# Attention steps behind a unit's own two instructions in a post-norm transformer layer

## The chip, the cores and the metric

The kernel runs on one core of one Trainium2 chip. The metric is device time in microseconds (us) from launch to end. All arithmetic is in fp32: a matrix product is made of three products of "high" and "low" parts (fp32r), high x high, high x low and low x high, so every operand is split into a rounded copy and the rest.

## The reference, cut to what matters

The input is 8 sequences of 512 tokens with 128 channels. Per sequence there are two sublayers, each followed by a layer norm.

```python
# attention without softmax, 16 heads of 8 channels
q, k, v = split(x @ qkv_w.T + qkv_b)
k, v = layernorm(k), layernorm(v)              # per head
kv = einsum('bhqd,bhqe->bhde', k, v) / Q * temperature + attn_bias
att = einsum('bhqd,bhde->bhqe', q, kv) + x
x = layernorm(x + gelu(att @ p1_w.T + p1_b) @ p2_w.T + p2_b + x)
# mixture of experts: 64 routed experts of 64, 6 picked in 4 of 8 groups, and a shared one of 128
h = silu(x @ eg_w) * (x @ eu_w)
x = layernorm(x + shared(x) + sum(comb[e] * (h[e] @ ed_w[e])))
```

Every expert is computed for every token, and multiplied by a weight that is zero where it wasn't picked.

## The kernel before, in words

All weights are held in the chip's on-chip memory (SBUF), channels on the 128 partitions. For one input the expert part is 33 units: unit 0 is the shared expert, each of the others two routed experts side by side. A pass (`batch`) takes one input through its 33 units, and between them, written out by hand, the attention of the next input. Pass 0 is unrolled, passes 1 to 6 run in a loop of two passes a turn, and pass 7 is unrolled and has no attention.

The work of one unit, by engine: TensorE makes the gate and the up product (`gate_up`, three 512-column matmuls each, L331 to L333). ScalarE applies silu (L587). VectorE multiplies it by the up product (`product`, L887). GpSimd multiplies the result by the token's expert weight (`scale`, L806). ScalarE makes the high part (`hidden_hi`, L597) two units later, VectorE the low part (`hidden_lo`, L902) three units later, and TensorE the down product (`down`) five units later, added up in one accumulator, `y_ps`. Units 0 and 18 use two of the banks that the attention otherwise uses (A[0] and A[1]); the others take turns on two pairs.

Each engine runs its own list in order and waits on semaphores. A step of the attention has a place: a unit's number and one of three positions. AHEAD is ahead of the unit's first instruction on that engine, AMID between its two (VectorE: product and hidden_lo; ScalarE: silu and hidden_hi; TensorE: gate_up and down), BEHIND after both. Where several steps share a place, they run in the order of the function `between`.

```python
def batch(b, side, first, last):          # VectorE
    for step in range(NS):
        between(b, side, first, last, (step, AHEAD))
        product(b, side, first, step)
        ...
        between(b, side, first, last, (step, AMID))
        ...
            hidden_lo(b, side, step - LO_LAG)
        ...
        between(b, side, first, last, (step, BEHIND))
```

The attention's steps, in order. `split_x` (ScalarE) and `rest_x` (VectorE, L910, writes x_lo) split the input. `kv_proj` (TensorE, L386) projects keys and values into A[0] and A[1]; it waits for x_lo and for product(0), which reads those banks. `add_bias`, `square_kv`, `sum_squares` and eleven root steps follow: the reciprocal root by Newton's method, steps 0 to 10, each a dependent VectorE instruction on 128 columns (`rsqrt`, L942 to L953; the table `KV_ROOTS` says which stand where). `normalise_kv` (VectorE), `split_kn` (ScalarE) and `rest_kn` (the first half on GpSimd, L809, the second on VectorE, L988) give the parts of k and v. `k_t_v` (TensorE, L405) makes k'v. `scale_ktv` (VectorE, L994 to L1004) and `add_ktv` (four additions of 128 columns, L1010 to L1020) make kvm, `split_kvm` (ScalarE, L651) and `rest_kvm` (VectorE, L1024) split it into kvm_hi and kvm_lo. `attend` (TensorE, ahead of unit 16's down product) needs both and q's parts. `add_x` (VectorE, L1029), `split_att` (ScalarE, L655) and `rest_att` (VectorE, L1033, writes att_lo) lead to `project_1` (TensorE, behind unit 18), `gelu` (ScalarE, L659), `split_ffn` (VectorE, L1038) and `project_2`. The first norm's squares (`square_cen`) and its eleven root steps, on 8 columns, stand in units 22 to 24 (`LN_ROOTS`); `norm_1`, `turn_xn`, `split_xn` and `rest_xn` give the next pass's input, and units 28 to 32 hold the choice of experts. `take_y`, `turn_y` (TensorE) and `square_y` (ScalarE) belong to the second norm of the input before. TensorE's own places are the same in both kernels.

Of the kernel before, what the change touches and what calls it, by code (L numbers as in the profile page):

```python
# [6 lines left out]
def post_ln_block(  # L7
# [56 lines left out]
    with ctx:  # L64
# [189 lines left out]
        def kn_part(t, part):  # L254
# [7 lines left out]
        AHEAD, AMID, BEHIND = range(3)  # L262
# [7 lines left out]
            PE_AT, turn_weights=(2, AMID), kv_proj_0=(2, AMID), q_proj=(3, BEHIND))  # L270
        ACT_AT = dict(
            split_x=(0, AHEAD), take_weights=(1, AMID), take_y=(4, BEHIND),
            square_kv_0=(2, BEHIND), square_kv_1=(3, BEHIND), split_q=(4, AMID),
            split_kn_0=(10, BEHIND), split_kn_1=(11, BEHIND), square_y=(15, AMID),
            split_kvm=(14, BEHIND), split_att=(16, BEHIND), gelu=(18, AMID), take_cen=(22, AHEAD),
            square_cen=(22, AMID), norm_1=(25, AMID), split_xn=(26, AMID), norm_2=(28, AHEAD),
            tanh=(29, AHEAD))
        POOL_AT = dict(
            rest_kn=(10, BEHIND))
        DVE_AT = dict(  # L280
            rest_x=(0, AMID), add_bias_0=(1, BEHIND), add_bias_1=(3, AHEAD),
            sum_squares_0=(3, BEHIND), sum_squares_1=(4, BEHIND), normalise_kv_0=(8, BEHIND),
            normalise_kv_1=(10, AMID), rest_kn=(11, BEHIND), rest_q=(12, AHEAD),
            scale_ktv=(13, BEHIND), add_ktv=(13, BEHIND), rest_kvm=(14, AMID), add_x=(16, AMID),
            rest_att=(16, BEHIND), split_ffn=(18, BEHIND), rest_xn=(27, AHEAD),
            scores=(28, BEHIND), pick_groups=(29, BEHIND), mask_scores=(29, BEHIND),
            pick_experts=(30, BEHIND), find_experts=(31, BEHIND), weigh=(32, AHEAD))

        KV_ROOTS = {(5, AMID): (0, 0), (5, BEHIND): (1, 2), (6, AHEAD): (3, 3), (6, AMID): (4, 4),
                    (6, BEHIND): (5, 5), (7, AMID): (6, 6), (7, BEHIND): (7, 7),  # L290
                    (8, AHEAD): (8, 8), (8, AMID): (9, 9), (8, BEHIND): (10, 10)}
        LN_ROOTS = {(22, AMID): (0, 0), (22, BEHIND): (1, 3), (23, AMID): (4, 5),
                    (23, BEHIND): (6, 6), (24, AHEAD): (7, 9), (24, AMID): (10, 10)}


        @block.sync
# [579 lines left out]
        def _(dve):  # L876
# [48 lines left out]
            def sum_squares(n, half):  # L925
                dve.wait_ge(s["ksq"], 2 * n + half + 1)
                t = slice(2 * half, 2 * half + 2)
                dve.tensor_reduce(ssq[:, 4 * half * NH:4 * (half + 1) * NH],
                                  kv_sq[:, t, :].rearrange("p t (g d) -> p (t g) d", d=HD),
                                  AX.X, ALU.add).then_inc(s["ksum"], 1)  # L930
# [30 lines left out]
            def kv_rstds(n, begin, end):  # L961

                if begin == 0:
                    dve.wait_ge(s["ksum"], 2 * n + 2)
                rsqrt(2 * n, KV, HD, A[0], kv_rs, begin, end)

            def ln_rstds(n, first, last, begin, end):


                if begin == 0 and not last:  # L970
                    dve.wait_ge(s["csq"], n + 1)
                if begin == 0 and not first:
                    dve.wait_ge(s["zsq"], n - 1)
                c = LN1 if first else LN2 if last else LNS
                ln_rsqrt(2 * n if last else 2 * n + 1, c, A[2], begin, end)
# [149 lines left out]
            def between(b, side, first, last, here):  # L1125
                n = b + 1
                if here in LN_ROOTS:
                    ln_rstds(n, first, last, *LN_ROOTS[here])
                if last:
# [9 lines left out]
                if DVE_AT["sum_squares_1"] == here:  # L1139
                    sum_squares(n, 1)  # L1140
                if here in KV_ROOTS:
                    kv_rstds(n, *KV_ROOTS[here])
                if DVE_AT["normalise_kv_0"] == here:
# [219 lines left out]
```

## Time and profile before

| | us |
|---|---|
| time, median of 3 runs | 711.94 |
| lowest, highest run | 711.88, 711.96 |
| profiled execution, time | 713.85 |
| its span, first to last instruction | 712.1 |
| TensorE busy | 673.6 (95%) |
| VectorE busy | 619.9 (87%) |
| GpSimd busy | 457.5 (64%) |
| ScalarE busy | 424.6 (60%) |
| mean granted TensorE clock | 0.983 |

A profile shows one execution. In a row of the order of time, the first number is the start in us from the span's start, the second the duration; what stands in square brackets is the engine's idle time just before and the instruction that ended it. PE is TensorE, DVE VectorE, ACT ScalarE, POOL GpSimd. An instruction that waits for a port or a turn after it was issued shows a longer duration, not idle time. Matmuls overlap in the records: their pitch is read from start to start.

### The profile page before, as it was taken

The numbers are of one execution on the slowest core, as the hardware profiler recorded it, in microseconds if no ns is written. First come the engines' busy times: TensorE is split into PE (matmuls) and PEld (weight loads), VectorE is DVE, ScalarE is ACT, GpSimd is POOL, SyncE is SP. The second block draws the span as 40 slices with busy tenths as digits, with TensorE's granted clock in tenths as the row PEclk, the third lists the DMA queues.
The fourth block names the chain that finished last, engine by engine and source line by source line (L and its number), as shares of the span: only waits on it lengthen the run. The fifth ranks groups of instructions, "written<-read, shape, count | busy, mean of one in ns | idle before, by whom it ended". The sixth has DMA issues, their size and how long they took to land.

```text
span 712.1 us, 11325 instructions
## 1 busy us (share of the span) xinstructions
PE 673.6 (95%) x3049; PEld 543.5 (76%) x3049; DVE 619.9 (87%) x1253; ACT 424.6 (60%) x867; POOL 457.5 (64%) x287
## 2 busy tenths in 40 slices
PE   7797999999999999989999999999999999999995
PEld 6576788777887778876887778877788768888883
DVE  5887999889888998879988898879988899895684
ACT  4355557565765567645775557655676547755653
POOL 4646677557765576646675567655766577667772
PEclk8998999999999999999999999999999999999999
DMA  5420000000000000100001000100000000000000
GB/s 214 132 87 1 0 16 1 1 1 1 0 31 1 0 1 1 31 0 0 0 1 29 0 0 0 30 2 0 1 0 30 0 0 0 15 1 1 0 16 15
DMA packets 7156, 11.88 MB, mean 17 GB/s; under 512 B 576, under 2 KB 4672, under 8 KB 7104
## 3 DMA queue, kind: packets, MB, share of 16 engines
q1 hardware_dynamic: 6816, 11.04, 4.6%
q14 instruction: 39, 0.32, 0.1%
q10 hardware_dynamic: 288, 0.30, 0.1%
q8 instruction: 13, 0.21, 0.1%
HBM read 9.25 MB, written 2.10 MB: 16 GB/s over the span
## 4 chain that ended last, share of the span: by engine, by line
PE 59%; POOL 15%; issue 13%; DVE 9%; ACT 2%; DMA 1%; DVEq 0%; POOLq 0%; SPq 0%; ACTq 0%
POOL work L806 15%; PE y_ps L331 6%; PE y_ps L333 6%; PE y_ps L332 6%; PE gate_ps L331 5%; PE gate_ps L332 5%; PE up_ps L331 5%; PE gate_ps L333 5%; PE up_ps L333 5%; PE up_ps L332 5%; PE a_ps L331 1%; PE a_ps L333 1%; PE a_ps L332 1%; DVE hid_lo L902 1%; DVE work L887 1%
## 5 line engine op out<-in xcount | busy, mean ns | idle before, releaser
L806 POOL TENSOR_TENSOR work<-work,comb 128x512 f32<-128x512 f32 x255 | 412.4, 1628 | 215.4 <-DVE work L887 211.3
L902 DVE TENSOR_TENSOR hid_lo<-work,hid_hi 128x512 fp32r<-128x512 f32 x264 | 255.9, 970 | 0.0
L587 ACT ACTIVATE work<-gate_ps 128x512 f32<-128x512 f32 x248 | 149.2, 602 | 154.1 <-PE gate_ps L333 153.2
L887 DVE TENSOR_TENSOR work<-work,up_ps 128x512 f32<-128x512 f32 x248 | 169.1, 682 | 47.4 <-ACT work L587 27.9
L597 ACT CAST hid_hi<-work 128x512 fp32r<-128x512 f32 x264 | 163.6, 620 | 23.4 <-POOL work L806 22.1
L331 PE MATMUL y_ps<-hid_hi,moe_hi 128*128 128x512 f32 x264 | 106.8, 405 | 6.6 <-ACT hid_hi L597 5.6
L333 PE MATMUL y_ps<-hid_hi,moe_lo 128*128 128x512 f32 x264 | 104.4, 395 | 0.0
L332 PE MATMUL y_ps<-hid_lo,moe_hi 128*128 128x512 f32 x264 | 103.3, 391 | 0.0
L331 PE MATMUL gate_ps<-xn_hi,moe_hi 128*128 128x512 f32 x248 | 99.0, 399 | 0.0
L331 PE MATMUL up_ps<-xn_hi,moe_hi 128*128 128x512 f32 x248 | 98.7, 398 | 0.0
L332 PE MATMUL gate_ps<-xn_lo,moe_hi 128*128 128x512 f32 x248 | 98.6, 398 | 0.0
L333 PE MATMUL gate_ps<-xn_hi,moe_lo 128*128 128x512 f32 x248 | 97.9, 395 | 0.0
L333 PE MATMUL up_ps<-xn_hi,moe_lo 128*128 128x512 f32 x248 | 97.4, 393 | 0.0
L332 PE MATMUL up_ps<-xn_lo,moe_hi 128*128 128x512 f32 x248 | 97.2, 392 | 0.0
L331 PEld LDWEIGHTS y_ps<-hid_hi,moe_hi 128*128 128x128 f32 x264 | 49.6, 188 | 22.0 <-ACT hid_hi L597 8.1
L333 PEld LDWEIGHTS y_ps<-hid_hi,moe_lo 128*128 128x128 f32 x264 | 49.5, 187 | 11.7
L331 PEld LDWEIGHTS up_ps<-xn_hi,moe_hi 128*128 128x128 f32 x248 | 46.8, 189 | 13.0 <-DVE work L887 1.6
L332 PEld LDWEIGHTS y_ps<-hid_lo,moe_hi 128*128 128x128 f32 x264 | 49.7, 188 | 8.6
L333 PEld LDWEIGHTS up_ps<-xn_hi,moe_lo 128*128 128x128 f32 x248 | 46.8, 189 | 11.1
L333 PEld LDWEIGHTS gate_ps<-xn_hi,moe_lo 128*128 128x128 f32 x248 | 46.9, 189 | 10.7
L332 PEld LDWEIGHTS up_ps<-xn_lo,moe_hi 128*128 128x128 f32 x248 | 46.9, 189 | 10.6
L332 PEld LDWEIGHTS gate_ps<-xn_lo,moe_hi 128*128 128x128 f32 x248 | 46.9, 189 | 10.5
(180 smaller groups left out, 868.1 us busy)
## 6 DMA issues: line engine op xcount, KB each, us to landing
work<-moe_w_in SPq DMA_DIRECT2D x9, 704.0 KB, 4.1
xt<-x_t_in SPq DMA_DIRECT2D x8, 256.0 KB, 2.7
out<-z_out SPq DMA_DIRECT2D x8, 256.0 KB, 2.2
shared<-proj_in SPq DMA_DIRECT2D x1, 352.0 KB, 3.0
row<-rows_in ACTq DMA_DIRECT2D x1, 288.0 KB, 6.0
col<-cols_in ACTq DMA_DIRECT2D x1, 7.0 KB, 3.2
```

The costliest lines, as they stand in the source:

```text
L331: pe.matmul(out, w_hi, m_hi, start=start, stop=False)
L332: pe.matmul(out, w_hi, m_lo, start=False, stop=False)
L333: return pe.matmul(out, w_lo, m_hi, start=False, stop=stop)
L587: act.activation(silu[step % S], banks(side, step)[0][:, :], ACT.Silu)\
L597: act.copy(hid_hi[k][:, :], hid[k]).then_inc(s_hhi, 1)
L806: pool.tensor_tensor(hid[k], hid[k], comb[:, :], ALU.mult).then_inc(s_scaled, 1)
L887: dve.tensor_tensor(hid[slot(side, step)], silu[step % S], banks(side, step)[1][:, :], ALU.mult).then_inc(s_prod, 1)
L902: dve.tensor_tensor(hid_lo[step % S][:, :], hid[k], hid_hi[k][:, :], ALU.subtract)\
```

## The change

Only the places change. On VectorE, the root steps of the keys and values move from AHEAD, AMID and BEHIND of units 5 to 8 to BEHIND alone; normalise_kv_1 from unit 10's middle to behind unit 9; add_ktv from unit 13 to behind unit 14; rest_kvm from unit 14's middle to behind unit 15; add_x from the middle of unit 16 to behind it; rest_att from unit 16 to 17; the norm's roots from units 22 to 24 to behind units 23 and 24. rest_x goes ahead of product(0). On ScalarE, split_q, gelu, square_y, square_cen, norm_1 and split_xn go from the middle of their unit to behind it, split_kvm from behind unit 14 to the middle of unit 15, and split_att from behind unit 16 to the middle of unit 17. No instruction is added or removed.

```diff
--- before.py
+++ after.py
@@ -270,27 +270,26 @@
             PE_AT, turn_weights=(2, AMID), kv_proj_0=(2, AMID), q_proj=(3, BEHIND))
         ACT_AT = dict(
             split_x=(0, AHEAD), take_weights=(1, AMID), take_y=(4, BEHIND),
-            square_kv_0=(2, BEHIND), square_kv_1=(3, BEHIND), split_q=(4, AMID),
-            split_kn_0=(10, BEHIND), split_kn_1=(11, BEHIND), square_y=(15, AMID),
-            split_kvm=(14, BEHIND), split_att=(16, BEHIND), gelu=(18, AMID), take_cen=(22, AHEAD),
-            square_cen=(22, AMID), norm_1=(25, AMID), split_xn=(26, AMID), norm_2=(28, AHEAD),
+            square_kv_0=(2, BEHIND), square_kv_1=(3, BEHIND), split_q=(4, BEHIND),
+            split_kn_0=(10, BEHIND), split_kn_1=(11, BEHIND), split_kvm=(15, AMID),
+            square_y=(15, BEHIND), split_att=(17, AMID), gelu=(18, BEHIND), take_cen=(22, AHEAD),
+            square_cen=(22, BEHIND), norm_1=(25, BEHIND), split_xn=(26, BEHIND),
+            norm_2=(28, AHEAD),
             tanh=(29, AHEAD))
         POOL_AT = dict(
             rest_kn=(10, BEHIND))
         DVE_AT = dict(
-            rest_x=(0, AMID), add_bias_0=(1, BEHIND), add_bias_1=(3, AHEAD),
+            rest_x=(0, AHEAD), add_bias_0=(1, BEHIND), add_bias_1=(3, AHEAD),
             sum_squares_0=(3, BEHIND), sum_squares_1=(4, BEHIND), normalise_kv_0=(8, BEHIND),
-            normalise_kv_1=(10, AMID), rest_kn=(11, BEHIND), rest_q=(12, AHEAD),
-            scale_ktv=(13, BEHIND), add_ktv=(13, BEHIND), rest_kvm=(14, AMID), add_x=(16, AMID),
-            rest_att=(16, BEHIND), split_ffn=(18, BEHIND), rest_xn=(27, AHEAD),
+            normalise_kv_1=(9, BEHIND), rest_kn=(11, BEHIND), rest_q=(12, AHEAD),
+            scale_ktv=(13, BEHIND), add_ktv=(14, BEHIND), rest_kvm=(15, BEHIND),
+            add_x=(16, BEHIND), rest_att=(17, BEHIND), split_ffn=(18, BEHIND), rest_xn=(27, AHEAD),
             scores=(28, BEHIND), pick_groups=(29, BEHIND), mask_scores=(29, BEHIND),
             pick_experts=(30, BEHIND), find_experts=(31, BEHIND), weigh=(32, AHEAD))
 
-        KV_ROOTS = {(5, AMID): (0, 0), (5, BEHIND): (1, 2), (6, AHEAD): (3, 3), (6, AMID): (4, 4),
-                    (6, BEHIND): (5, 5), (7, AMID): (6, 6), (7, BEHIND): (7, 7),
-                    (8, AHEAD): (8, 8), (8, AMID): (9, 9), (8, BEHIND): (10, 10)}
-        LN_ROOTS = {(22, AMID): (0, 0), (22, BEHIND): (1, 3), (23, AMID): (4, 5),
-                    (23, BEHIND): (6, 6), (24, AHEAD): (7, 9), (24, AMID): (10, 10)}
+        KV_ROOTS = {(5, BEHIND): (0, 2), (6, BEHIND): (3, 5), (7, BEHIND): (6, 8),
+                    (8, BEHIND): (9, 10)}
+        LN_ROOTS = {(23, BEHIND): (0, 4), (24, BEHIND): (5, 10)}
 
 
         @block.sync
```

## Rows read from the trace of the kernel before

**Rows 1.** The page's first part: busy time, share of span, instructions by engine.
```profile
PE 673.6 (95%) x3049; PEld 543.5 (76%) x3049; DVE 619.9 (87%) x1253; ACT 424.6 (60%) x867; POOL 457.5 (64%) x287
```

**Rows 2.** TensorE's waits: total us, times, longest.
```profile
PE a_ps L405 <- DVE kn L988: 6.4, 8, 1.6
...
PE y_ps L331 <- ACT hid_hi L597: 5.6, 8, 0.9
...
PE a_ps L386 <- DVE x_lo L910: 5.6, 6, 1.8
```

**Rows 3.** Order of time, TensorE, pass 2, unit 9 to unit 18.
```profile
240.00 0.39 PE L331 MATMUL gate_ps<-xn_hi,moe_hi 128*128 128x512 f32 x1
...
244.76 0.47 PE L331 MATMUL y_ps<-hid_hi,moe_hi 128*128 128x512 f32 x1 [0.71 <-ACT hid_hi L597]
...
252.01 1.20 PE L405 MATMUL a_ps<-kn 128*128 128x258 f32 x8 [0.67 <-DVE kn L988]
...
260.21 0.40 PE L331 MATMUL a_ps<-q_hi,kvm_hi 128*128 128x512 f32 x1
...
265.74 0.40 PE L331 MATMUL a_ps<-att_hi,proj_hi 128*128 128x512 f32 x1
```

**Rows 4.** Order of time, VectorE and GpSimd, units 4 and 7.
```profile
231.49 0.69 DVE L902 TENSOR_TENSOR hid_lo<-work,hid_hi 128x512 fp32r<-128x512 f32 x1
...
231.65 1.68 POOL L806 TENSOR_TENSOR work<-work,comb 128x512 f32<-128x512 f32 x1 [1.10 <-DVE work L887]
...
239.58 0.29 DVE L951 SCALAR_TENSOR_TENSOR a_ps<-a_ps,rs 128x128 f32<-128x128 f32 x1
...
239.73 1.30 POOL L806 TENSOR_TENSOR work<-work,comb 128x512 f32<-128x512 f32 x1 [1.42 <-DVE work L887]
...
239.78 1.80 DVE L902 TENSOR_TENSOR hid_lo<-work,hid_hi 128x512 fp32r<-128x512 f32 x1
```

**Rows 5.** Order of time, VectorE and GpSimd: the setup, then units 10 to 16.
```profile
54.85 2.10 DVE L1080 TENSOR_TENSOR group_on<-group,group_left 128x32 f32<-128x32 f32 x1
...
249.67 1.65 POOL L809 TENSOR_TENSOR kn<-kv_room,kn 128x512 fp32r<-128x512 f32 x1
...
250.18 1.68 DVE L988 TENSOR_TENSOR kn<-kv_room,kn 128x512 fp32r<-128x512 f32 x1
...
256.07 0.65 DVE L1004 SCALAR_TENSOR_TENSOR w<-m,k_tot 128x128 f32<-128x128 f32 x1
...
257.44 0.29 DVE L1020 TENSOR_TENSOR w<-w 128x128 f32<-128x128 f32 x1
...
257.65 0.68 DVE L887 TENSOR_TENSOR work<-work,up_ps 128x512 f32<-128x512 f32 x1
...
258.25 0.28 DVE L1024 TENSOR_TENSOR kvm_lo<-w,kvm_hi 128x128 fp32r<-128x128 f32 x1
...
263.34 1.62 DVE L1033 TENSOR_TENSOR att_lo<-shared,att_hi 128x512 fp32r<-128x512 f32 x1
```

**Rows 6.** Order of time around x_lo: pass 2, then kv_proj of passes 3, 5.
```profile
220.26 1.67 POOL L806 TENSOR_TENSOR work<-work,comb 128x512 f32<-128x512 f32 x1 [1.69 <-DVE work L887]
...
220.70 0.68 DVE L887 TENSOR_TENSOR work<-work,a_ps 128x512 f32<-128x512 f32 x1
...
221.30 1.18 DVE L910 TENSOR_TENSOR x_lo<-xt,x_hi 128x512 fp32r<-128x512 f32 x1
...
222.72 0.38 PE L386 MATMUL a_ps<-proj_hi,x_hi 128*128 128x256 f32 x1 [0.53 <-DVE x_lo L910]
...
305.54 0.38 PE L386 MATMUL a_ps<-proj_hi,x_hi 128*128 128x256 f32 x1 [1.81 <-DVE x_lo L910]
...
471.40 0.38 PE L386 MATMUL a_ps<-proj_hi,x_hi 128*128 128x256 f32 x1 [1.72 <-DVE x_lo L910]
```

**Rows 7.** Windows: stretch, us, busy by engine, granted clock, DMA share, GB/s.
```profile
306.00:308.00 2.00, 2.00 (x8) 1.74 (x8) 1.71 (x3) 0.00 (x0) 1.34 (x1) 0.50 0.00 0
...
472.00:474.00 2.00, 2.00 (x14) 1.77 (x13) 1.64 (x4) 0.91 (x2) 1.48 (x1) 1.00 0.00 0
```

## Prediction

> **What bounds the kernel now.** I read the page's busy times first [rows 1]: TensorE is busy for 95% of the span, with 3049 matmuls. So the time is TensorE's own work plus its waits. Within passes 1 to 6 it runs without a break except at four places, which the table of TensorE's waits names [rows 2]: before k_t_v (8 waits, 6.4 us), before a down product (8, 5.6 us) and before kv_proj (6, 5.6 us on x_lo). The fourth is a wait of 0.17 us on hid_lo just ahead of the second of these.
>
> Then I read one pass as TensorE's order of time [rows 3]; times below are of pass 2. From attend's start (260.21) to project_1's (265.74) lie 24 matmuls of 512 columns and no gap, so one costs 0.230 us and a unit of nine 2.08 us. From unit 9's gate (240.00) to k_t_v (252.01) lie 42 of them, 9.70 us, but 12.01 us pass: 2.31 us are lost at the down products and at k_t_v. From k_t_v to attend 8.2 us pass without a gap, because attend's last input, kvm_lo, is complete at 258.53 [rows 5], 1.7 us early.
>
> Next, why VectorE was late at the down products. GpSimd's scale(s) starts as soon as product(s) ends. Where hidden_lo follows product directly, it takes 0.69 us and the multiplication behind it 1.68 us, ending 1.84 us after hidden_lo began (231.49 to 233.33). Where a root step stands between, the multiplication is first (1.30 us) and hidden_lo takes 1.80 us [rows 4]. The loser waits for the winner's end. The page's mean of hidden_lo, 970 ns over 264, says how common this is; product, with an operand in PSUM, stays at 0.68 us. After a wait the turns alternate: GpSimd's rest_kn (249.67 to 251.32) waited for VectorE's hidden_lo; VectorE's own rest_kn, issued right behind that hidden_lo at 250.18, waited for GpSimd and ended at 251.86, 0.54 us after it [rows 5].
>
> **Part 1: roots and normalise_kv behind the two instructions.** In units 5 to 8 hidden_lo now goes ahead of the multiplication, so up to 1.1 us per unit comes back on VectorE. Three roots in a row take about 3 x 0.3 = 0.9 us (one lasts 0.29) [rows 4], and with product and hidden_lo at 0.60 us each from start to start (220.70 to 221.30) [rows 6] a unit is 2.1 us of VectorE's time, TensorE's own pace. So VectorE is on time in units 6 to 10 and the waits before the down products go. At k_t_v I replay unit 11: product starts about 1.0 us after the up matmuls start (three starts, the last matmul's 0.4 us and a signal), hidden_lo 0.6 us later finds GpSimd at its own rest_kn, and VectorE's rest_kn then waits for scale(11) as it did before. It ends at 249.9 where TensorE arrives at 249.70: a wait of 0.35 us is left (bounds: 0, if hidden_lo gets in ahead of GpSimd's rest_kn, by 0.1 us; 0.83, the lost time of before). Gain: 2.31 - 0.35 = 1.96 us per pass.
>
> **Part 2: add_ktv to unit 14, split_kvm and rest_kvm to unit 15.** Attend stays behind unit 16's up matmuls. I count from k, the start of k_t_v. Up to scale_ktv the order is unchanged, and its last instruction (L1004) starts at k + 4.06 and lasts 0.65 [rows 5]; the next starts at k + 4.64. Before, the four additions followed at once and were complete at k + 5.72 (257.73), and rest_kvm at k + 6.5. Now:
> product(14) at k + 4.64; hidden_lo(11) at k + 5.24; scale(14) waits behind it and ends at k + 5.24 + 1.84 = k + 7.08. add_ktv stands at k + 5.84, all its operands in SBUF. If it loses its turn as rest_kn did, the first addition ends just after k + 7.08 and the last at about k + 8.0 (one takes 0.29, and the four 1.08 us before).
> product(15) at k + 7.95, hidden_lo(12) at k + 8.55; scale(15) ends at k + 10.39; rest_kvm, again behind hidden_lo, again loses its turn and ends at k + 10.5. ScalarE's split_kvm (kvm + 0.35) is ready long before. TensorE, 0.15 to 0.2 us after, starts attend at k + 10.7 instead of k + 8.2: a new wait of 2.5 us per pass. Nothing else is queued on TensorE that could run in it.
>
> Do 128-column additions wait for GpSimd at all? The trace has no add_ktv beside a multiplication, so I bound it. Lower bound nothing: the additions of before, with GpSimd idle, take 0.28. Upper bound a whole multiplication, 1.2 us each time: L1004, the same 128 columns with two SBUF operands, takes 0.65 beside one, and a comparison of only 32 columns (L1080) took 2.10 us in the setup, where GpSimd split the weights [rows 5]. I take the upper bound; both ends stay for the range.
> The Trainium skill (SBUF — State Buffer, "Who interferes with whom") speaks against this part: VectorE instructions with two inputs in SBUF and GpSimd instructions that read SBUF lock each other out for a whole instruction, and issue order decides. By it the additions and rest_kvm lose, as here; if it held only for wide tiles, the sum would be the first rival's.
>
> **Part 3: add_x, rest_att, split_att, gelu.** add_x behind unit 16's pair ends about 2.3 us after attend starts, and TensorE wants it (unit 18's banks) at 3.45: covered. rest_att moves to unit 17: that up starts at attend + 2.08, product(17) at + 3.05, hidden_lo(14) at + 3.65, scale(17) ends at + 5.49, rest_att, which waited for GpSimd before too (1.62 us), ends 0.54 later at + 6.03, and project_1 starts at + 6.2 instead of + 5.53: 0.65 us per pass. gelu waits for project_1 in both kernels; hidden_hi ahead of it costs nothing.
>
> **Part 4: the second layer norm and the rest.** The 11 small roots (0.2 us apart) now start 2 us later but are not cut up by blocked low parts; by the same replay they end within 0.1 us of before. square_cen, norm_1 and split_xn wait for the same signals as before. split_q behind take_y delays unit 5's silu by 0.4 us, made up by unit 6. Zero.
>
> **Part 5: x_lo ahead of product(0).** kv_proj waits for both: product(0) frees its banks. In passes 1, 2, 4 and 6 the last multiplication of the pass before (220.26, waiting for a low part, then 1.2 us) holds x_lo until 222.48 [rows 6]. Issued 0.6 us earlier it still ends at 222.48, and product(0) comes after: 223.08, so kv_proj starts 0.6 us later than 222.72. In passes 3 and 5, behind the loop's jump, GpSimd is idle and the pair only changes places: zero.
>
> **Sum.** Passes 1 to 6: -1.96 + 2.5 + 0.65 = +1.2 each, +7.2. Pass 0 has no turn_y (attend wanted 0.4 us earlier) and lost about 0.8 us less before: +2.4, an estimate by the same terms. x_lo: 4 x 0.6 = +2.4. Together +12.0.
> The clock: after the wait of 1.81 us at 305.54 the granted clock was 0.50 for some 3.4 us, which costs half of that, 1.7 us; after 1.72 us at 471.40 it stayed 1.00 [rows 6, 7]. The seven new waits of 2.5 us are longer than either; none to all of them may lower it (0 to 12 us). I take three, less what project_1's wait absorbs: 3 x 1.4 = +4.
> Against the profiled execution's own 713.85 us (span 712.1 and 1.75 around it) that is 729.9; the runs' median, 711.94, is 1.9 lower: 728.
>
> **Rivals.**
> First, faster: the small additions and rest_kvm are not held. Then add_ktv ends at k + 6.9, product(15) at k + 6.87 and hidden_lo(12) at k + 7.47 follow, rest_kvm ends at k + 8.35, attend waits 0.3. Per pass -1.96 + 0.3 + 0.65 = -1.0; with pass 0 at +0.1 and x_lo +2.4: 711.94 - 6.0 + 2.5 = 708.4. For it: 0.28 us in every add_ktv of before; against it: L1004 and the 2.10. It decides from the point where the first addition gets its turn ahead of a waiting scale(14).
> Second, no change: VectorE reaches unit 15 on TensorE's pace, and only rest_kvm is held (attend + 1.0). Per pass -0.3, with x_lo and pass 0 (+1.0): 713, within or just over no change. Against it: scale_ktv alone keeps VectorE busy to k + 4.6.
> Third, slower still: the clock falls after each of the seven waits: 712 + 12 + 12 = 736.
> That the change does not do what it says holds for part 5: the low part is issued earlier but not complete earlier; that is in the sum.
>
> **Numbers.** Forecast with three clock falls, and its neighbours with fewer or more: 0.81, its own range 718 to 738 (the third rival holds 0.10 of it). First rival 0.11, second 0.08. A difference under 0.2% (1.4 us) can't be told from none by this kernel's runs. Faster 0.11, same 0.05, slower 0.84; the range that leaves out no more than 2 in 10 runs from 714 to 739.
>
> **What would show it.** Right: hidden_lo at 0.69 in units 5 to 8; no TensorE wait at the down products; L1010 or L1024 over 1 us; a TensorE wait of over 2 us before attend, named by kvm_lo; 0.5 us on att_lo; kv_proj released by product(0). Wrong: L1010 at 0.28 with GpSimd's multiplication waiting behind it, or attend without a wait. If attend's wait is there and the time is near 720, the clock did not fall.

## The result and the profile after

The changed kernel takes 723.90 us (median of 4 runs, 722.85 to 725.91) against 711.95 us for the kernel before (median of 4 runs, 711.88 to 714.78): 1.0166 times as long, 95% interval 1.0138 to 1.0194. It is slower by 12 us. The profiled execution is the slowest of its four, 725.91 us with a span of 724.2 us; its setup, which is the same code in both, ended 1.9 us later (pass 0's first matmul of unit 0 starts at 52.97 against 51.06). Some of that was won back in pass 0: a stretch at the half clock ended sooner, and 0.7 us were left there (67.98 against 67.25).

In the code after, line numbers behind the tables are one less: hidden_lo is L901, product L886, scale L805, add_ktv L1009 to L1019, rest_kvm L1023. First the page's busy times, as in [rows 1], and its line of hidden_lo.

```profile
PE 677.7 (94%) x3049; PEld 548.9 (76%) x3049; DVE 583.1 (81%) x1253; ACT 422.9 (58%) x867; POOL 471.2 (65%) x287
L901 DVE TENSOR_TENSOR hid_lo<-work,hid_hi 128x512 fp32r<-128x512 f32 x264 | 195.2, 740 | 0.0
```

VectorE is busy for 37 us less with the same 1253 instructions, hidden_lo's mean fell from 970 to 740 ns, and yet the kernel is slower. TensorE's waits tell where it went, as in [rows 2] (total us, times, longest):

```profile
PE a_ps L330 <- issue: 17.3, 12, 2.7
PE a_ps L385 <- DVE work L886: 6.5, 6, 1.4
...
PE y_ps L330 <- ACT hid_hi L596: 0.9, 1, 0.9
PE a_ps L404 <- DVE kn L987: 0.6, 1, 0.6
```

The waits before the down products and k_t_v are gone in the passes (the 0.9 and 0.6 left are at the very end and in the setup). In their place stand 17.3 us at attend and project_1 (both L330 into a_ps), put down to "issue": attend and project_1 each wait for several signals, and the table names no releaser. Seven of the twelve waits are attend's, 15.25 us together, one in each pass that has an attention. TensorE's order of time in pass 2, as in [rows 3], and further down VectorE and GpSimd, show it:

```profile
246.07 0.39 PE L330 MATMUL gate_ps<-xn_hi,moe_hi 128*128 128x512 f32 x1
...
255.78 1.13 PE L404 MATMUL a_ps<-kn 128*128 128x258 f32 x8
...
265.99 0.47 PE L330 MATMUL a_ps<-q_hi,kvm_hi 128*128 128x512 f32 x1 [1.91 <-issue]
...
272.19 0.47 PE L330 MATMUL a_ps<-att_hi,proj_hi 128*128 128x512 f32 x1 [0.42 <-issue]
```

From unit 9's gate to k_t_v 9.71 us pass, 2.30 less than before and no more than the matmuls take. From k_t_v to attend it is 10.21 instead of 8.20, to project_1 6.20 instead of 5.53.

VectorE and GpSimd, units 7 and 10 to 17 of pass 2, as in [rows 4, 5]:

```profile
244.15 0.69 DVE L901 TENSOR_TENSOR hid_lo<-work,hid_hi 128x512 fp32r<-128x512 f32 x1
244.31 1.68 POOL L805 TENSOR_TENSOR work<-work,comb 128x512 f32<-128x512 f32 x1 [0.40 <-DVE work L886]
...
252.47 0.69 DVE L901 TENSOR_TENSOR hid_lo<-work,hid_hi 128x512 fp32r<-128x512 f32 x1
252.57 1.66 POOL L808 TENSOR_TENSOR kn<-kv_room,kn 128x512 fp32r<-128x512 f32 x1
...
258.99 0.65 DVE L1003 SCALAR_TENSOR_TENSOR w<-m,k_tot 128x128 f32<-128x128 f32 x1
...
260.61 0.68 DVE L901 TENSOR_TENSOR hid_lo<-work,hid_hi 128x512 fp32r<-128x512 f32 x1
260.77 1.68 POOL L805 TENSOR_TENSOR work<-work,comb 128x512 f32<-128x512 f32 x1 [1.28 <-DVE work L886]
261.21 1.39 DVE L1009 TENSOR_TENSOR w<-shared 128x128 f32<-128x128 f32 x1
...
263.93 0.69 DVE L901 TENSOR_TENSOR hid_lo<-work,hid_hi 128x512 fp32r<-128x512 f32 x1
264.09 1.65 POOL L805 TENSOR_TENSOR work<-work,comb 128x512 f32<-128x512 f32 x1 [1.63 <-DVE work L886]
264.53 1.35 DVE L1023 TENSOR_TENSOR kvm_lo<-w,kvm_hi 128x128 fp32r<-128x128 f32 x1
...
269.86 1.68 POOL L805 TENSOR_TENSOR work<-work,comb 128x512 f32<-128x512 f32 x1 [1.11 <-DVE work L886]
270.30 1.79 DVE L1032 TENSOR_TENSOR att_lo<-shared,att_hi 128x512 fp32r<-128x512 f32 x1
```

The same pattern stands three times. hidden_lo runs at 0.69, GpSimd's multiplication has meanwhile been issued and is next, and the attention's step behind hidden_lo, issued before the multiplication got going, waits for its end: the addition 1.39 us instead of 0.28, rest_kvm 1.35 instead of 0.28, rest_att 1.79 (1.62 before, where it waited too). rest_kvm ends at 265.88 and attend starts at 265.99; rest_att ends at 272.09 and project_1 starts at 272.19.

Around x_lo, passes 2 and 3, as in [rows 6]:

```profile
225.97 1.66 POOL L805 TENSOR_TENSOR work<-work,comb 128x512 f32<-128x512 f32 x1 [1.68 <-DVE work L886]
...
226.41 1.77 DVE L909 TENSOR_TENSOR x_lo<-xt,x_hi 128x512 fp32r<-128x512 f32 x1
...
228.11 0.68 DVE L886 TENSOR_TENSOR work<-work,a_ps 128x512 f32<-128x512 f32 x1
...
228.84 0.38 PE L385 MATMUL a_ps<-proj_hi,x_hi 128*128 128x256 f32 x1 [0.94 <-DVE work L886]
...
311.70 0.38 PE L385 MATMUL a_ps<-proj_hi,x_hi 128*128 128x256 f32 x1 [1.41 <-DVE work L886]
```

x_lo is issued earlier and lasts 1.77 us, because it waits for the multiplication; kv_proj is now released by product(0). Last the granted clock behind attend in passes 0, 1, 3, 5 and 6, as in [rows 7]:

```profile
100.00:103.00 3.00, 3.00 (x9) 2.36 (x8) 0.94 (x2) 0.50 (x2) 1.48 (x1) 0.56 0.17 62
184.00:187.00 3.00, 3.00 (x15) 2.44 (x14) 2.10 (x4) 1.43 (x4) 1.67 (x1) 1.00 0.00 0
...
350.00:352.00 2.00, 2.00 (x6) 1.58 (x5) 1.70 (x3) 0.23 (x1) 1.48 (x1) 0.50 0.00 0
...
517.00:519.00 2.00, 2.00 (x6) 1.52 (x6) 1.91 (x3) 0.46 (x1) 1.24 (x1) 0.50 0.00 0
602.00:604.00 2.00, 2.00 (x7) 1.58 (x6) 0.84 (x2) 0.42 (x1) 1.38 (x1) 0.53 0.00 0
```

Behind four of the seven waits before attend (passes 0, 3, 5 and 6) it was 0.50 for a while (1.2 of 2.4 GHz); the windows of passes 0 and 6 hold some time at the full clock too. Behind the other three, pass 1 among them, it stayed 1.00. The one fall inside the passes of before, behind kv_proj of pass 3, did not come. The mean granted clock of the four runs was 0.975 (the profiled one), 0.981, 0.981 and 0.981.

### The profile page after: what moved, and what is told of

The parts are those of the page before. It is cut to its first block, busy times and chain, and to the rows that moved or that the text cites. A ratio compares the mean times of both kernels' runs of the same rounds, so it can differ in the third digit from the quotient of the medians.

```text
span 724.2 us, 11325 instructions
## 1 busy us (share of the span) xinstructions
PE 677.7 (94%) x3049; PEld 548.9 (76%) x3049; DVE 583.1 (81%) x1253; ACT 422.9 (58%) x867; POOL 471.2 (65%) x287
## 4 chain that ended last, share of the span: by engine, by line
PE 81%; DVE 11%; issue 5%; ACT 1%; DMA 1%; DVEq 0%; SPq 0%; ACTq 0%
PE y_ps L332 8%; PE y_ps L330 8%; PE y_ps L331 8%; PE gate_ps L331 7%; PE gate_ps L330 7%; PE up_ps L330 7%; PE gate_ps L332 7%; PE up_ps L331 7%; PE up_ps L332 7%; PE a_ps L330 2%; PE a_ps L331 2%; PE a_ps L332 2%; DVE hid_lo L901 1%; DVE work L886 1%; PE a_ps L385 1%
## 5 line engine op out<-in xcount | busy, mean ns | idle before, releaser
L805 POOL TENSOR_TENSOR work<-work,comb 128x512 f32<-128x512 f32 x255 | 427.8, 1681 | 211.9 <-DVE work L886 208.1
L886 DVE TENSOR_TENSOR work<-work,up_ps 128x512 f32<-128x512 f32 x248 | 170.0, 685 | 94.2 <-ACT work L586 73.4
L901 DVE TENSOR_TENSOR hid_lo<-work,hid_hi 128x512 fp32r<-128x512 f32 x264 | 195.2, 740 | 0.0
L330 PE MATMUL y_ps<-hid_hi,moe_hi 128*128 128x512 f32 x264 | 106.6, 404 | 0.9 <-ACT hid_hi L596 0.9
L330 PE MATMUL gate_ps<-xn_hi,moe_hi 128*128 128x512 f32 x248 | 99.3, 400 | 0.0
L330 PE MATMUL up_ps<-xn_hi,moe_hi 128*128 128x512 f32 x248 | 98.3, 396 | 0.0
L330 PEld LDWEIGHTS y_ps<-hid_hi,moe_hi 128*128 128x128 f32 x264 | 50.2, 190 | 11.0 <-ACT hid_hi L596 1.3
L330 PEld LDWEIGHTS up_ps<-xn_hi,moe_hi 128*128 128x128 f32 x248 | 46.9, 189 | 11.8
```

Of the source, the lines that this page charges most:

```text
L330: pe.matmul(out, w_hi, m_hi, start=start, stop=False)
L805: pool.tensor_tensor(hid[k], hid[k], comb[:, :], ALU.mult).then_inc(s_scaled, 1)
L886: dve.tensor_tensor(hid[slot(side, step)], silu[step % S], banks(side, step)[1][:, :], ALU.mult).then_inc(s_prod, 1)
L901: dve.tensor_tensor(hid_lo[step % S][:, :], hid[k], hid_hi[k][:, :], ALU.subtract)\
```

## The experiments

The theory is that of the forecast: the moved steps lose their turn to GpSimd, attend waits, and the clock falls behind some of the waits. The rival is that the order alone counts, the two pairs of product and hidden_lo put ahead. Kernels of one group ran on one chip, whose runs of before had medians of 713.1 (a), 712.6 (b) and 712.1 us (c). Where kernels of different chips are compared, the difference of their medians is given first, and then the difference of what each gains on its own chip's before. The diffs are shortened to the places that differ.

**a1: the kernel after, the three kvm steps back.**

```diff
-split_kvm=(15, AMID)  add_ktv=(14, BEHIND)  rest_kvm=(15, BEHIND)
+split_kvm=(14, BEHIND)  add_ktv=(13, BEHIND)  rest_kvm=(14, AMID)
```

> The kernel after, with add_ktv, split_kvm and rest_kvm at the places of before. If the new wait before attend is what made it slower, the wait (1.9 to 2.7 us in seven passes, 15.3 us together) goes, and with it one or two falls of the granted clock: 705 to 708 us, under the time of before. If the loss comes from rest_att, from x_lo or from a clock that falls anyway, 716 us or more.

703.11 us (702.76 to 705.21), ratio to before 0.9862 (0.9836 to 0.9888). TensorE's waits of a1:

```profile
PE a_ps L385 <- DVE work L886: 6.6, 6, 1.4
...
PE a_ps L330 <- issue: 3.1, 6, 0.6
```

The waits at attend are gone; the 3.1 us are project_1's. Its time is 2 us below the expected 705 to 708, which had counted on one or two falls of the clock fewer; its profile has none inside the passes, where that of the kernel after has four. Three steps moved by about a unit are worth 20.8 us (22.0 by each chip's own before). Their waits make 15.3 us of it, plus about 0.17 us each to get going (in pass 2 attend starts 2.08 us after the next matmul was due, of which 1.91 are listed as idle). The rest, 4 to 6 us, is about what three falls of 1.7 us each would cost; that it is the clock is an estimate from these profiles.

**a2: every place of the kernel after, but no second SBUF operand.** w2 and kvm lie in PSUM, and the first two additions are reductions over the pair:

```diff
+w2, kvm = A[0][:, 0:P], A[0][:, P:2 * P]
...
-dve.tensor_tensor(w2[:, :], by_k[:, 0, :], by_k[:, 1, :], ALU.add)
+dve.tensor_reduce(w2, by_k.rearrange("p a c -> p c a"), AX.X, ALU.add)
...
-dve.tensor_tensor(w3[:, :], by_v[:, 0, :], by_v[:, 1, :], ALU.add)
+dve.tensor_reduce(w3[:, :], by_v.rearrange("p a c -> p c a"), AX.X, ALU.add)
```

> The kernel after with every place kept, but none of the four additions and rest_kvm reads two SBUF operands: two of the additions become reductions of one operand, and their sum and kvm lie in PSUM. If these steps lose their turn to GpSimd's multiplication, the first of them falls from 1.39 us to about 0.4 and kvm_lo's from 1.35 to 0.3, attend's wait falls below 0.4 us, and the time to 706 to 710 us. If only the two pairs of product and hidden_lo put ahead of them matter, the steps last as long after their issue as now and the time stays at 721 us or more.

706.17 us (704.61 to 707.18), ratio 0.9895 (0.9871 to 0.9919). VectorE beside GpSimd in pass 2 of a2:

```profile
254.85 0.69 DVE L902 TENSOR_TENSOR hid_lo<-work,hid_hi 128x512 fp32r<-128x512 f32 x1
255.01 1.68 POOL L806 TENSOR_TENSOR work<-work,comb 128x512 f32<-128x512 f32 x1 [1.31 <-DVE work L887]
255.45 0.43 DVE L1010 TENSOR_REDUCE a_ps<-shared 128x128 f32<-128x256 f32 x1
...
257.51 1.67 POOL L806 TENSOR_TENSOR work<-work,comb 128x512 f32<-128x512 f32 x1 [0.82 <-DVE work L887]
257.95 0.28 DVE L1024 TENSOR_TENSOR kvm_lo<-a_ps,kvm_hi 128x128 fp32r<-128x128 f32 x1
```

The steps stand where they stood and GpSimd multiplies beside them, but nothing is held: 0.43 and 0.28 us. attend waits 0.4 us in passes 1, 3 and 5, 0.8 in pass 0 and not at all in 2, 4 and 6. So it is the turn, not the order. By the Trainium skill (SBUF — State Buffer, "Who interferes with whom") a reduction on this chip never contends with GpSimd, and a VectorE instruction with two SBUF inputs does; the 0.43 and the 1.39 us agree.

**a3: the kernel before with part 1 alone.**

```diff
-normalise_kv_1=(10, AMID)
+normalise_kv_1=(9, BEHIND)
-KV_ROOTS in AHEAD, AMID and BEHIND of units 5 to 8
+KV_ROOTS = {(5, BEHIND): (0, 2), (6, BEHIND): (3, 5), (7, BEHIND): (6, 8), (8, BEHIND): (9, 10)}
```

> The kernel before with the root steps of keys and values and normalise_kv_1 at the places of after, nothing else. If hidden_lo directly behind product frees VectorE, the waits before the down products and k_t_v go: 2.3 us in each of six passes and 0.8 in pass 0, 697 to 699 us. If that gain is given back at a later wait (attend, project_1 or kv_proj), 705 us or more.

696.96 us (695.14 to 697.33), ratio 0.9763 (0.9737 to 0.9789): at the lower end of what was expected, 16.2 us faster than before on that chip, and faster than both kernels. Its waits in the passes:

```profile
PE a_ps L385 <- DVE x_lo L909: 5.8, 6, 2.0
```

**a4 and b2: x_lo.** a4 is the kernel after with rest_x=(0, AMID); b2 is a3 with rest_x=(0, AHEAD).

> The kernel after with rest_x behind product(0) again. If kv_proj waits for both and GpSimd's last multiplication holds x_lo, its wait goes back from 0.94 to 0.5 us in passes 1, 2, 4 and 6 and from 1.4 to 1.8 in passes 3 and 5: about 0.8 us less in all, 722 to 724 us, no difference that counts. If the low part in front is a gain, 3 us more.

> The kernel of run a3 (roots and normalise_kv_1 moved) with x_lo in front of product(0). kv_proj waits 0.4 us more in passes 1, 2, 4 and 6 and 0.4 less in passes 3 and 5: 697 to 698 us, the same as a3. If the order of the pair does not matter at all, 697.0; if the low part in front is a gain, 694.

a4: 722.15 us (719.67 to 726.05); b2: 697.28 us (696.01 to 698.30). a4 is 1.75 us faster than the kernel after (2.9 by each chip's own before) and b2 0.3 us slower than a3 (0.9); the six runs of a4 alone spread over 6 us. The low part in front of product 0 gains nothing and costs next to nothing.

**b1: a1 with add_x, rest_att, split_att and gelu back too** (the diff is against a1).

```diff
-split_att=(17, AMID), gelu=(18, BEHIND)  add_x=(16, BEHIND), rest_att=(17, BEHIND)
+split_att=(16, BEHIND), gelu=(18, AMID)  add_x=(16, AMID), rest_att=(16, BEHIND)
```

> The kernel of run a1 with add_x, rest_att, split_att and gelu at the places of before too, so that the moved roots, the norm's steps and x_lo in front are left. If rest_att's lost turn is what project_1 waits for, its wait (0.4 to 0.7 us in each of seven passes) goes: 698 to 700 us, against 703.1 of a1. If project_1 is late for another reason, 702 us or more.

697.24 us (696.40 to 699.51), ratio 0.9781 (0.9756 to 0.9806); no wait at project_1 is listed. It came out 0.8 us below the expected 698 to 700. Part 3 cost 5.9 us (5.3 by each chip's own before). In a1's profile its waits are 3.8 us at project_1 and 0.4 us on add_x in pass 0, which the forecast had as covered.

**b3: a3 with part 4** (the norm's roots and ScalarE's five places).

> The kernel of run a3 with the norm's roots and ScalarE's split_q, square_y, square_cen, norm_1 and split_xn behind their units. By the replay they end within 0.1 us of before and nothing waits for them: 696 to 698 us, as a3. If the norm's chain, which is no more than 0.1 us ahead of turn_xn, becomes a wait: 0.2 us or more in seven passes, over 698.5.

697.02 us (696.37 to 697.48): nothing, as expected.

**c1 and c2: the two held steps apart.** Both are a3 with split_kvm=(15, AMID) and square_y=(15, BEHIND). c1 moves rest_kvm alone to (15, BEHIND). c2 moves add_ktv to (14, BEHIND) and rest_kvm to (15, AMID), ahead of hidden_lo.

> The kernel of run a3 with split_kvm in unit 15's middle and rest_kvm behind unit 15 (square_y behind unit 15 so that it is not ahead of split_kvm); add_ktv stays behind unit 13. If rest_kvm alone loses its turn to scale(15), it lasts 1.35 us and attend waits about 1.0 us in seven passes: 703 to 705 us. If only its place behind one more pair counts, it ends before TensorE is there: 697 us.

> The kernel of run a3 with add_ktv behind unit 14 and split_kvm and rest_kvm in unit 15's middle, ahead of hidden_lo (square_y behind unit 15). If the additions lose their turn to scale(14) and rest_kvm, issued ahead of scale(15), does not: the first addition 1.39 us, rest_kvm 0.28, attend waits about 0.5 us: 699 to 701 us. If the additions' turn makes up the whole wait before attend in the kernel after: 710 us or more.

c1: 709.19 us (707.54 to 711.89), ratio 0.9958 (0.9941 to 0.9974). c2: 702.15 us (700.27 to 704.39), ratio 0.9866 (0.9842 to 0.9890). The groups of c1, then of c2 (busy us, mean ns of one, idle before):

```profile
L1023 DVE TENSOR_TENSOR kvm_lo<-w,kvm_hi 128x128 fp32r<-128x128 f32 x8 | 9.8, 1225 | 0.4 <-ACT kvm_hi L650 0.4
L1009 DVE TENSOR_TENSOR w<-shared 128x128 f32<-128x128 f32 x8 | 2.2, 280 | 0.0
```

```profile
L1009 DVE TENSOR_TENSOR w<-shared 128x128 f32<-128x128 f32 x8 | 10.0, 1250 | 0.0
L1023 DVE TENSOR_TENSOR kvm_lo<-w,kvm_hi 128x128 fp32r<-128x128 f32 x8 | 2.3, 286 | 0.4 <-ACT kvm_hi L650 0.4
```

Each of the two steps is held only where it stands behind a hidden_lo. TensorE's waits before attend, in c1 (all seven) and in c2 (four of the seven):

```profile
PE a_ps L330 <- issue: 9.5, 7, 2.1
```

```profile
PE a_ps L330 <- ACT kvm_hi L650: 2.8, 4, 1.0
```

c1 missed its expected time by 4 us: attend waited 0.85 us in passes 2, 4 and 6, but 1.64 to 1.66 in 1, 3 and 5 and 2.06 in pass 0, 9.55 in all instead of 7. c2's waits sum to 3.5 us, as expected, but its time is 1.2 us above the expected 699 to 701; no run shows why. Against a3, c1 is 12.2 us slower and c2 5.2 (13.3 and 6.2 by each chip's own before): in these places rest_kvm's turn is the dearer of the two, as the first addition's is partly covered by the time that attend has to spare (1.7 us in the kernel before).

**b4: a3 and TensorE's kv_proj_0 behind unit 2's up matmuls**, to test what is left.

```diff
-kv_proj_0=(1, BEHIND)  add_bias_0=(1, BEHIND)
+kv_proj_0=(2, AMID)  add_bias_0=(2, BEHIND)
```

> The kernel of run a3 with TensorE's first half of kv_proj behind unit 2's up matmuls, 1.4 us later, and add_bias_0 behind unit 2. If the wait on x_lo (5.8 us in six passes, and the fall of the clock that follows one of them) is only a matter of TensorE's place, it goes but for 0.4 us in passes 3 and 5: 690 to 692 us. If VectorE then delays the squares and roots, the time comes back at k_t_v: 696 us or more.

690.63 us (688.91 to 692.82), ratio 0.9703 (0.9675 to 0.9731): 3% faster than before. The wait on x_lo in b4:

```profile
PE a_ps L385 <- DVE x_lo L909: 0.7, 2, 0.4
```

Its time is as expected, 6.3 us under a3 (5.8 by each chip's own before). What is left of the wait stands in passes 3 and 5, and no other wait came in its place in the passes.

## Why the prediction was right, and where it was off

The sign and the main mechanism held: the turn on VectorE and GpSimd, the wait before attend, and the half clock behind some of these waits. Part 5 failed as it was worked out. The forecast of 728 us was 4 us above the 723.9 measured, inside its range; Part 1 was sized some 3 us too small and Part 5 some 2 us too large, and Part 3 some 1 us too small, which gave part of it back. Term by term:

- Part 1, -1.96 us per pass: 2.30 measured in pass 2. Of k_t_v's wait of 0.35 us nothing came in pass 2 (the lower bound) and 0.12 in pass 1, so the term was too small: some 13 us forecast with pass 0, 16.2 measured by a3 (15.0 to 18.8).
- The race at k_t_v (which of two instructions is issued first), "hidden_lo finds GpSimd at its own rest_kn": true in passes 0, 1, 3 and 5, false in 2, 4 and 6 (252.47 against 252.57 above), by the 0.1 us that was named as its bound. Where it was true, rest_kn came only 0.1 us late: in pass 1 it ended at 172.84, and k_t_v started at 173.00, 9.83 us after unit 9's gate instead of 9.71, which the table of waits does not list. The rows of pass 1:

```profile
169.40 1.20 POOL L808 TENSOR_TENSOR kn<-kv_room,kn 128x512 fp32r<-128x512 f32 x1
...
169.57 1.57 DVE L901 TENSOR_TENSOR hid_lo<-work,hid_hi 128x512 fp32r<-128x512 f32 x1
```

- Part 2, attend at k + 10.7: 10.62 in pass 1 and 10.21 in pass 2, where the race went the other way and scale_ktv started earlier. L1009 and L1023 were held as forecast. As listed, the wait is 1.9 us in passes 2, 4 and 6 and 2.3 to 2.7 in the others, and no row names kvm_lo as its releaser. With the clock it was forecast at 7 x 2.5 + 4 = 21.5 us, and 20.8 (22.0) by a1.
- Part 3, 0.65 us per pass, 4.6 in all: 0.67 in pass 2, 5.9 (5.3) by b1.
- Part 4, zero: b3 agrees.
- Part 5, the failed step: 0.6 us later in passes 1, 2, 4 and 6, and zero in 3 and 5, +2.4 together. Measured: kv_proj waits 0.4 us more in pass 2 (0.94 against 0.53), because TensorE started 0.05 us after product(0) ended and not the 0.24 that had passed after x_lo; and in pass 3 the wait is 0.4 us shorter (1.41 against 1.81), half of it for the same reason and half because VectorE's idle time at the loop's jump was 1.46 us instead of 1.67. The six waits sum to 6.5 us against 5.6. What it costs, b2 against a3, is 0.3 us (0.9), less than can be told.
- The clock: three falls forecast; four stand in the profiled execution and one of before went. The other three runs were not traced; their higher mean clock (0.981 against 0.975) fits fewer falls. That the number came near three is luck: in a4, whose seven waits before attend are as long (1.92 to 2.67 us), the half clock followed one of them, pass 1's of 2.26 us, and two of kv_proj's of 1.85 us.

The first rival (small additions not held, 708 us) is what a2 made of the kernel: 706. The second had the additions unheld and rest_kvm held, against 1.39 us and a wait of 1.9 us or more; the third had a fall behind all seven waits, against four.

What stays open: why waits of 2.26 us (pass 1) and 1.93 us (pass 6) were followed by the full and the half clock, the longer by the full, and why the same waits had four falls in one kernel's profile and one in a4's; why TensorE follows product sooner than x_lo; and why odd and even passes differ at the race, beyond that they are the first and second of a loop's turn.

## What to carry to other kernels

In this kernel VectorE and GpSimd take turns where both read two operands from SBUF, and VectorE's instruction right behind the one that won is the one that loses. Putting such a step behind a pair hands the next turn to the other engine, however short the step is: 128 columns lasted 1.39 us instead of 0.28. Move such steps off a chain that something waits for, or give them an operand in PSUM, before moving their place. And test each part of a reordering by itself: here one part was worth 16 us and another cost some 21.

## What the runs showed of the hardware that was not expected

hidden_lo and GpSimd's rest_kn, issued within 0.1 to 0.2 us of each other, went in one order in passes 0, 1, 3 and 5 and in the other in 2, 4 and 6. From the end of the last input to TensorE's start passed 0.05 us behind product (kernel after) and 0.24 us behind x_lo (kernel before), at the same kv_proj of pass 2. The half clock followed a wait of 1.93 us and did not follow two of 1.91 and one of 2.26 us in the same execution, and in a4 it followed one of 2.26 us and not those of 2.27, 2.29 and 2.67. So the length of a wait alone does not tell.
